# A fused attention and FFN kernel: k's elu in one VectorE step, the low half of x on GpSimd, y transposed in pairs, another start

## What was changed

- BP holds its 64 columns twice. Before, each copy was its own product; now one product of 128 columns reads B twice by a broadcast.
- The first chunk of x is loaded as the third transfer of SyncE's queue, where ACT's queue had it second.
- A buffer of zeros is multiplied seven times on TensorE before anything else; nothing reads the result.
- y is transposed two tiles of 128 tokens at a time.
- k's elu is one DVE step, as q's was; ACT then adds 1.
- The low half of x is subtracted by GpSimd from the copy of x in SBUF, where DVE read PSUM; x's banks are released by ACT's copies, k's by the one DVE step.
- The lists of jobs of all engines are put in another order, of which only pieces are shown.

```diff
+            sp.dma_start(x_in[0][:], x_v[0]).then_inc(x_loaded[0], 16)
             sp.dma_start(wqkv_in[:, 0:2, :], tiled(W_qkv)[:, 0:2, :]).then_inc(ld_qkv[0], 16)
...
-            def y_transpose(m, b, t):
-                sp.wait_ge(s_yw, 2 * m + t // 2 + 1)
-                wait(sp, gu_ps, TT * (m - 2) + t + 1)
-                sp.dma_start_transpose(yqT[b][:, :, t * P:(t + 1) * P], yw[:, t, :]).then_inc(yT_in[t], 16)
+            def y_transpose(m, b, g):
+                sp.wait_ge(s_yw, 2 * m + g + 1)
+                wait(sp, gu_ps, TT * (m - 2) + 2 * g + 2)
+                sp.dma_start_transpose(yqT[b][:, 2 * KD * g:2 * KD * (g + 1), :],
+                                       yw[:, 2 * g:2 * g + 2, :].rearrange("p t d -> p (t d)")).then_inc(yT_in[g], 16)
...
-                for i in range(2 * KD):
+                for m in range(KD):
                     for k in range(KD):
-                        last = mm(prep_bank("BP")[:, i * ER1:(i + 1) * ER1], wpT[:, k, (i // 2) * P:(i // 2 + 1) * P],
-                                  b1_in[:, :, k * R:(k + 1) * R], k == 0, k == KD - 1)
+                        last = mm(prep_bank("BP")[:, m * 2 * ER1:(m + 1) * 2 * ER1], wpT[:, k, m * P:(m + 1) * P],
+                                  b1_in[:, :, k * R:(k + 1) * R].unsqueeze(1).to_broadcast([P, 2, E1, R]),
+                                  k == 0, k == KD - 1)
...
-            HEAD_USER = {"xT0": (s_xT, 2, 1), "xT1": (s_xT, 2, 2), "z": (s_zf, 1, 1),
-                         "k0": (s_kphi, 2, 1), "q0": (s_qelu, 2, 1), "v0": (s_kv, 2, 1),
-                         "k1": (s_kphi, 2, 2), "q1": (s_qelu, 2, 2), "v1": (s_kv, 2, 2)}
+            HEAD_USER = {"xT0": (s_xhi, 2, 1), "xT1": (s_xhi, 2, 2), "z": (s_zf, 1, 1),
+                         "k0": (s_kelu, 2, 1), "q0": (s_qelu, 2, 1), "v0": (s_kv, 2, 1),
+                         "k1": (s_kelu, 2, 2), "q1": (s_qelu, 2, 2), "v1": (s_kv, 2, 2)}
...
+            def warm_up():
+
+                pe.wait_ge(s_dconst, 1)
+                for _ in range(7):
+                    mm(ps_dn[:], hw[0][:, 0:P], hw[0][:, 0:512], True, True)
+
             def start_up():
 
                 a1_transposes()
-                x_transposes(0, 0, 0)
                 qkv_transposes(1)
                 zw_product()
+                x_transposes(0, 0, 0)
                 x_transposes(0, 0, 1)
...
+            def phi_k(n, k):
+                act.wait_ge(s_kelu, 2 * n + k + 1)
+                nc.scalar.activation(kphi[:, k, :], kphi[:, k, :], ACT.Identity, bias=one[:]).then_inc(s_kphi, 1)
...
-            act.dma_start(x_in[0][:], x_v[0]).then_inc(x_loaded[0], 16)
...
+            def x_low(n, b, k):
+                pool.wait_ge(s_xhi, 2 * n + k + 1)
+                nc.gpsimd.tensor_tensor(xT[b][1][:, k, :], xTf[b][:, k, :], xT[b][0][:, k, :].bitcast(F32),
+                                        ALU.subtract).then_inc(s_xT, 1)
...
+            V.memset(hw[0][:], 0.0).then_inc(s_dconst, 1)
             V.memset(eps[:], ATTN_EPS).then_inc(s_dconst, 1)
...
-            def x_low(n, b, k):
-                dve.wait_ge(s_xhi, 2 * n + k + 1)
-                V.tensor_tensor(xT[b][1][:, k, :], head_bank(b, f"xT{k}")[:], xT[b][0][:, k, :].bitcast(F32),
-                                ALU.subtract).then_inc(s_xT, 1)
...
-            def elu_k(n, k):
+            def elu_k(n, b, k):
                 o = kphi[:, k, :]
                 dve.wait_ge(s_exp, 4 * n + 2 * k + 1)
-
-                V.tensor_scalar(o, o, 1.0, 1.0, ALU.subtract, ALU.add).then_inc(s_elu, 1)
-
-            def phi_k(n, b, k):
-                o = kphi[:, k, :]
-                dve.wait_ge(s_elu, 2 * n + k + 1)
-                V.scalar_tensor_tensor(o, head_bank(b, f"k{k}")[:], 1.0, o, ALU.add, ALU.max).then_inc(s_kphi, 1)
+                V.scalar_tensor_tensor(o, o, 1.0, head_bank(b, f"k{k}")[:], ALU.subtract, ALU.max).then_inc(s_kelu, 1)
```

More of the change, by code:

```diff
@@ L150, in adaln_attn_ffn_kernel @@
         unmagic = sb("unmagic", [P, 1])
+        one = sb("one", [P, 1])
         magic = sb("magic", [P, 1])
@@ L193, in adaln_attn_ffn_kernel @@
         x1k = [tile([P, TT, D]) for _ in range(2)]
-        yqT = [tile([P, KD, CH], BF16) for _ in range(2)]
+        yqT = [tile([P, TT * KD, P], BF16) for _ in range(2)]
         gu = tile([P, TT, F2])
@@ L231, in adaln_attn_ffn_kernel @@
         s_ystat, s_yq, s_yw, s_x1k = sem("s_ystat"), sem("s_yq"), sem("s_yw"), sem("s_x1k")
-        yT_in, hT_in = [sem(f"yT_in{t}") for t in range(TT)], [sem(f"hT_in{i}") for i in range(2)]
+        yT_in, hT_in = [sem(f"yT_in{g}") for g in range(2)], [sem(f"hT_in{i}") for i in range(2)]
         s_hw = sem("s_hw")
@@ L379, in start_up @@
                 hid_transpose(2, 1)
+                y_transpose(3, 1, 1)
+                store(1, 1)
+                store(1, 2)
+                hid_transpose(2, 3)
                 store(1, 3)
[L381 to L384, removed]
                 hid_transpose(2, 2)
-                y_transpose(3, 1, 3)
+                load_x(6, 0)
+                y_transpose(4, 0, 0)
+                hid_transpose(3, 0)
@@ L387, in start_up @@
+                store(2, 2)
+                hid_transpose(3, 1)
                 load_x(7, 1)
-                hid_transpose(2, 3)
+                store(2, 3)
+                y_transpose(4, 0, 1)
                 store(2, 0)
[L390 to L394, removed]
+                store(3, 0)
                 store(2, 1)
+                hid_transpose(3, 3)
@@ L436, in start_up @@
                 store(6, 3)
+                store(6, 0)
+                store(7, 0)
                 store(7, 1)
-                store(7, 0)
                 store(7, 2)
@@ L804, in start_up @@
                 y_job(0, 0, 1)
+                qkv_job(2, 0, "k0")
+                qkv_job(2, 0, "q0")
                 spread_scales("sd", OT, OT + KD)
-                qkv_job(2, 0, "k0")
+                qkv_job(2, 0, "v0")
+                x1k_job(0, 0, 0)
+                qkv_job(2, 0, "k1")
+                x1k_job(0, 0, 1)
                 gate_up(0, 0, 0)
-                qkv_job(2, 0, "q0")
-                x1k_job(0, 0, 0)
+                out_job(1, 0)
+                qkv_job(2, 0, "q1")
+                out_job(1, 1)
                 gate_up(0, 0, 1)
-                x1k_job(0, 0, 1)
-                qkv_job(2, 0, "v0")
-                out_job(1, 0)
+                qkv_job(2, 0, "v1")
                 gate_up(0, 0, 2)
-                out_job(1, 1)
-                qkv_job(2, 0, "k1")
+                xa_job(1, 1)
+                x_transposes(3, 1, 0)
+                x_transposes(3, 1, 1)
+                y_job(1, 1, 0)
                 gate_up(0, 0, 3)
[L818 to L822, removed]
+                z_job(3, 1)
                 y_job(1, 1, 1)
-                x_transposes(3, 1, 1)
+                qkv_job(3, 1, "k0")
                 gate_up(1, 1, 0)
-                z_job(3, 1)
-                down(0, 0)
+                qkv_job(3, 1, "q0")
                 x1k_job(1, 1, 0)
@@ L1160, in start_up @@
                 x1_high(0, 1)
+                w1_copy(2)
+                wd_copy(0)
                 x_high(2, 0, 0)
                 x_high(2, 0, 1)
-                w1_copy(2)
-                wd_copy(0)
+                first_inverse(1, 0)
+                y_quantise(0, 0, 0)
+                z_high(2)
+                first_inverse(1, 1)
                 wd_copy(1)
+                exp_of(2, 0, "k0")
+                y_quantise(0, 0, 1)
+                exp_of(2, 0, "q0")
                 sw_copy(0)
-                y_quantise(0, 0, 0)
@@ L1180, in start_up @@
                 silu(0, 0, 0)
+                phi_k(2, 1)
+                x1_high(1, 0)
+                nc.scalar.preload_act_table_set("natural_log_exp_and_others")
+                exp_of(2, 0, "q1")
+                x1_high(1, 1)
+                first_inverse(2, 0)
+                nc.scalar.preload_act_table_set("silu_and_others")
                 silu(0, 0, 1)
-                x1_high(1, 0)
+                x_high(3, 1, 0)
+                x_high(3, 1, 1)
                 silu(0, 0, 2)
-                x1_high(1, 1)
@@ L1206, in start_up @@
-                x1k_copy(1, 1, 1)
-                hid_quantise(0, 3)
-                exp_of(3, 1, "k0")
+                exp_of(3, 1, "k0")
+                y_quantise(1, 1, 1)
+                first_inverse(2, 1)
+                x1k_copy(1, 1, 0)
+                exp_of(3, 1, "q0")
+                x1k_copy(1, 1, 1)
+                hid_whole(0, 1)
+                phi_k(3, 0)
                 nc.scalar.preload_act_table_set("silu_and_others")
@@ L1456, in start_up @@
             def start_up():
+                x_low(0, 0, 0)
+                x_low(0, 0, 1)
                 weight_quantise(0)
@@ L1463, in start_up @@
                 weight_quantise(5)
+                weight_quantise(6)
+                weight_quantise(7)
                 phi_q(0, 0)
-                weight_quantise(6)
```

(200 more changed lines are left out.)

631 lines of the change are left out of this document (284 added, 347 removed).

## The computation

```python
# h = x -> conditioned layer 1 -> linear attention -> residual -> conditioned layer 2 -> quantised FFN -> residual
base = x @ W_base.T;  z = (x @ Wt.T) @ A[idx1].T;  c = base + ((z @ B_w[idx1].T) @ Wp.T) * scaling[idx1]
q, k, v = split(c @ W_qkv.T, 3);  q, k = elu(q) + 1, elu(k) + 1
attn = q * cumsum(k * v, seq) / (q * cumsum(k, seq) + 1e-9)
x = x + attn @ W_out.T * 0.25
y = x @ W2.T + scalings[idx2] * ((x @ A2[idx2].T) @ Bm[idx2].T)
gate, up = split(quant(y) @ quant(w_gate_up).T, 2)        # quant: row maximum / 127, rounded
x = x + quant(silu(gate) * up) @ quant(w_down).T
```

## Where the time went without the edit

| | before |
|---|---|
| median of 3 runs | 322.7 us (322.09 to 322.82) |
| the profiled execution | 319.7 us |
| its span in the trace | 317.9 us |
| TensorE products (PE) busy | 283.2 us, 89% |
| VectorE (DVE) busy | 260.4 us, 82% |
| ScalarE (ACT) busy | 242.4 us, 76% |
| GpSimd (POOL) busy | 193.3 us, 61% |
| last chain by engine: PE, DVE, ACT, POOL, DMA | 37%, 7%, 5%, 3%, 3% |

### Its profile

The page is one execution under the profiler, slowest core; times in us unless marked ns, Lnnn a source line. Parts: engine busy times, 40 slices in busy tenths (PEclk is TensorE's granted clock), DMA queues, the critical chain, the costliest instruction groups (busy, mean ns, idle before and its releaser), DMA issues.

```text
span 317.9 us, 4757 instructions
## 1 busy us (share of the span) xinstructions
PE 283.2 (89%) x1474; PEld 202.2 (64%) x1488; DVE 260.4 (82%) x402; ACT 242.4 (76%) x389; POOL 193.3 (61%) x184
## 2 busy tenths in 40 slices
PE   0999979999998998999999999999998989689843
PEld 0967666677576657765786568666776467348432
DVE  2268869579989989997999799987899899887871
ACT  1434456587799999999899988977899978646993
POOL 1003467753685478486967676749457967684573
PEclk9999999999999999999999999999999999999999
DMA  7962000030000212148005500420124121331212
GB/s 243 328 162 69 0 1 0 2 133 19 17 1 17 44 24 52 26 106 199 0 27 130 130 0 9 93 41 0 27 51 100 27 42 33 99 66 43 76 35 83
DMA packets 44552, 20.30 MB, mean 64 GB/s; under 512 B 32176, under 2 KB 44272, under 8 KB 44528
## 3 DMA queue, kind: packets, MB, share of 16 engines
q1 hardware_dynamic: 43920, 19.42, 24.2%
q10 hardware_dynamic: 608, 0.59, 0.6%
HBM read 8.98 MB, written 4.19 MB: 41 GB/s over the span
## 4 chain that ended last, share of the span: by engine, by line
PE 37%; DVE 7%; issue 5%; ACT 5%; POOL 3%; DMA 3%; SPq 1%; POOLq 0%; DVEq 0%; ACTq 0%
PE ps_front L450 27%; PE ps_gu L450 5%; PE ps_dn L450 2%; ACT shared L976 2%; DMA shared<-yw 1%; PE ps_front L705 1%; DVE shared L1758 1%; DVE hmax L1877 1%; DMA shared<-hw 1%; DVE shared L1871 1%; POOL den L1425 1%; ACT hw L1117 1%; POOL x1T_lo L1436 1%; DVE shared L1898 1%; POOL shared L1454 1%
## 5 line engine op out<-in xcount | busy, mean ns | idle before, releaser
L1441 POOL TENSOR_TENSOR shared<-shared 128x704 f32<-128x704 f32 x32 | 54.0, 1706 | 8.5 <-ACT shared L1094 8.5
L1871 DVE TENSOR_TENSOR shared<-sw_b,ps_gu 128x1408 f32<-128x1408 f32 x30 | 48.4, 1614 | 9.0 <-PE ps_gu L450 8.9
L450 PE MATMUL ps_front<-xT_hi,Wc_hi 128*128 128x512 f32 x96 | 43.8, 456 | 1.1 <-DVE kphi L1788 1.1
L450 PE MATMUL ps_gu<-W1T,shared 128*128 128x512 bf16 (+1 forms) x166 | 37.8, 360 | 5.5 <-DMA shared<-yw 3.1
L450 PE MATMUL ps_front<-xT_lo,Wc_hi 128*128 128x512 f32 x96 | 38.1, 397 | 0.0
L450 PE MATMUL ps_front<-xT_hi,Wc_lo 128*128 128x512 f32 x96 | 38.0, 396 | 0.0
L1432 POOL TENSOR_TENSOR attn<-rcp,num 128x512 f32<-128x512 f32 x16 | 21.4, 1338 | 26.2 <-DVE rcp L1821 26.2
L1094 ACT ACTIVATE shared<-shared,ymax 128x704 f32<-128x704 f32 x32 | 27.6, 879 | 8.6 <-DVE shared L1871 8.3
L1425 POOL TENSOR_TENSOR num<-qphi,kvsum 128x512 f32<-128x512 f32 x16 | 23.6, 1476 | 16.3 <-DVE kvsum L1810 14.2
L450 PEld LDWEIGHTS ps_gu<-W1T,shared 128*128 128x128 bf16 x180 | 16.0, 97 | 26.4 <-issue 7.0
L1454 POOL TENSOR_TENSOR shared<-shared 128x256 f32<-128x256 f32 x32 | 25.5, 805 | 11.1 <-DVE shared L1898 11.1
(11 more groups left out here) (198 smaller groups left out, 759.8 us busy)
## 6 DMA issues: line engine op xcount, KB each, us to landing
out_dram<-shared SPq DMA_DIRECT2D x32, 128.0 KB, 1.9
x_in<-in_x_dram SPq DMA_DIRECT2D x7, 512.0 KB, 4.5
shared<-in_L_ffn_w_gate_up_dram SPq DMA_DIRECT2D x1, 1408.0 KB, 8.7
shared<-in_L_attn_W_qkv_dram SPq DMA_DIRECT2D x3, 256.0 KB, 5.0
shared<-in_L_ffn_w_down_dram SPq DMA_DIRECT2D x1, 704.0 KB, 10.0
x_in<-in_x_dram ACTq DMA_DIRECT2D x1, 512.0 KB, 6.6
shared<-yw SPq DMA_TRANSPOSE x32, 2.3
shared<-hw SPq DMA_TRANSPOSE x24, 2.8
```

The lines of the kernel that those rows point to most:

```text
L450: return nc.tensor.matmul(o, lhsT, rhs, start=start, stop=stop)
L1441: nc.gpsimd.tensor_tensor(gu[:, j, F:F2], gu[:, j, F:F2], gu[:, j, 0:F], ALU.mult).then_inc(s_hid, 1)
L1871: V.tensor_tensor(gu[:, j, :], sw_b[:], gu_bank(m, j)[:, 0:F2], ALU.mult).then_inc(s_gu, 1)
```

## Measured

The kernel now needs 1.5% less time.

| | before | after |
|---|---|---|
| median | 322.6 us (322.09 to 322.82) | 317.76 us (317.16 to 318.05) |
| ratio after to before | | 0.985, 95% interval 0.9831 to 0.9868 |
| span in the trace | 317.9 us | 316.2 us |
| PE, DVE, ACT, POOL busy | 283.2, 260.4, 242.4, 193.3 us | 289.2, 255.0, 256.4, 220.2 us |

The change makes the kernel 1.5% faster, 4.8 us. The traces differ by 1.7 us only: the profiled execution of before, 319.7 us, lies under its own median; the clock granted to TensorE was 0.998 of full speed in it and 0.978 in the trace of after. So the traces are used for the places of gains and losses, and the times for their sizes. A ratio with its interval is worked out from the undisturbed (fast) executions alone, so it can differ from the quotient of the two medians beside it by up to 0.6%.

The account below looks back on a forecast made before the run. The prediction took TensorE to set the pace, busy 38.65 of 40.00 us from 110 to 150, so the gain had to come from its idle time: 322.7 - 2 (start) - 2 (middle and end) = 318.7 us, range 314 to 323.

Parts of the forecast that it names:

- 2 us at the start: First 40 us: W_qkv's transposes and the product after them go ahead of x; 2 us off, an estimate, B's halved product included.
- The idle time of the first 40 us: TensorE's largest idle piece, 9.19 us, most of it before 8.06, when x's transposes begin after a wait for its load.
- The zeros were put down as free: Start: the warm-up products were to fall into time in which TensorE has nothing to do; no size given.
- DVE waits shorten and banks come free earlier; 2 us more: Middle and end: shorter DVE waits and earlier free banks were to take 2 us more off TensorE's idle time.
- The sum of durations: Steady part: DVE loses 20 us of steps, GpSimd gains 22 us, ACT gains sixteen additions, 9.6 us.
- its strongest way to be wrong: Steady part: ACT becomes pace-setter, half its 9.6 us shows, the start gives back 2: 325.5 us; slower had chance 0.17.
- its sum for ACT: From 110 to 150 us: ACT has 2.01 us free and a step there gains 1.2 us, so it fits, barely.
- The paired transposes of y: Transposing y in pairs was to cost about as much latency as it saves issues; no net gain counted.
- ACT's added step alone gives the lead back: Follow-up rival: with the addition of 1 on DVE the time would fall 1 us or more, below 316.8; no chance given.
- GpSimd's added work lengthens the scans: Follow-up rival: with the subtraction on DVE, scans return to about 40 us and the ratio falls below 0.982; no chance given.

## Looking back

### Why the total came out and its two halves did not

**The cause of the gain is the start.** The prediction said 318.7 us, made of 2 us at the start and 2 us from relieved engines in the middle and at the end. The kernel takes 317.76 us. But the new start alone, put into the kernel before, without the products of zeros, took 315.38 us against 320.94 (ratio 0.9818, 0.9787 to 0.985), 5.6 us; and all the rest of the change, with the old start, took 324.6 against 320.94 (1.0111, 1.007 to 1.0153), 3.7 us slower. A gain of nearly three times the forecast was partly given back by a part that was forecast to gain; that the total came within 1 us of the forecast is luck. The two do not add up exactly: their product is 0.993, the whole change has 0.985. The traces show one place where they help each other: from the first z product of chunk 0 to that of chunk 4 the kernel after took 118.9 us, where before took 120.7, before with the new start 120.3 (121.6 without the zeros), and the kernel after with the old start 120.6. The zeros may be another part of that difference, since without them the kernel after took 0.9971 of before (0.9916 to 1.0026).

**The start was mis-sized: 2 us forecast, 5.6 us measured.** The idle time of the first 40 us was read rightly, 9.19 us with most of it ahead of the landing of x, and the work that could go there was named. The size was a guess, though the timeline gave most of it. Before, TensorE's steady work began at 8.06 us with x; the transposes of W_qkv did not wait for x but for their place in the list. In the new order without the zeros it began at 4.83 us, as soon as the first transposes were done: 8.06 - 4.83 = 3.2 us. BP's single product took 0.84 us off a group of 3.62 us. By the first z product the lead was 18.69 - 14.10 = 4.6 us in the traces, and it was still 317.9 - 314.0 = 3.9 us at the end. In the kernel before, whose TensorE was busy 97% of its middle, a lead at the start passed to the end nearly whole.

**The zeros were put down as free, and that is all that was shown.** They fill time in which TensorE has nothing to do, as forecast. With them the eight products with A1T, which make ZW, took 1.13 us instead of 1.92, but in the kernel before TensorE then waited 1.44 us for x, and the times with and without them, 0.980 and 0.9818, can't be told apart.

**The step that failed: "DVE waits shorten and banks come free earlier; 2 us more".** The sum of durations held: 19.4 us were taken off DVE, 22.0 us came to GpSimd, 11.4 us to ACT (9.6 forecast, as the addition takes 711 ns and not 600). But in place of 2 us less the rest of the change took 3.7 us more with the old start, a part of which may be a lower mean granted clock (0.983 against 0.990 of before beside it). Two things ate the gain, and a third only looks as if it did.

- DVE did not get its 19.4 us. Its busy time fell by 260.4 - 255.0 = 5.4 us only. The two scans took 47.6 us instead of 39.9, the two Newton steps of the reciprocal 24.1 instead of 22.1, the rounding of y 9.2 instead of 7.6; the steps that read PSUM kept their lengths (qphi 677 and 678 ns).
- ACT became the fullest engine in the middle: from 110 to 150 us it was busy 38.94 us of 40.00 after, 39.60 with the old start, while TensorE fell from 38.65 to 36.52 and 36.39. That ACT might become the pace-setter was what the prediction named as its strongest way to be wrong. What its sum for ACT left out were three table loads of 1.28 us that the new list brings, since it leaves the table of silu in place ahead of an exponential. With one load in their place TensorE was busy 37.51 us of the 40, and the stretch between the first z products of chunks 4 and 5 fell from 35.83 to 33.50 us (33.12 before), so in the traces the loads are 2.3 of the 2.7 us lost there; but the kernel with the old start went only from 1.0111 to 1.0078 of before, and the intervals overlap, so the time doesn't confirm it.
- The last stretch, from chunk 7's z product on, took 86.2 us after and 83.7 before. The clock granted to TensorE was 0.92 in it after and 0.99 before, and TensorE was busy 70.6 us instead of 66.1 with as many products (388 and 389). In the other traces the length goes with the clock too: 84.8 us at 0.97 with the lists of before, 84.4 at 0.98 and 85.5 at 0.96 with the new ones. So these 2.6 us are not shown to be a loss of the new lists; without them the two spans would differ by 4.3 us instead of 1.7, near the 4.8 of the medians. Why the clock fell isn't shown: executions of the kernel before had mean clocks from 0.977 to 0.998, those of the kernel after from 0.978 to 0.992.

The paired transposes of y cost nothing that can be seen: TensorE's waits for transposed y fell from 3.5 to 1.5 us in all. They were not tried alone either.

**The rivals.** That ACT's added step alone gives the lead back found no support: with the addition of 1 on DVE the kernel after was 2.0% slower, not faster, though that run loads DVE with 12.2 us as well. That GpSimd's added work lengthens the scans fell: with the subtraction on DVE they still took 46.8 us. What remains is the new lists as a whole, with the moved steps and the paired transposes in them. Within them DVE can't do without its relief, yet the lists of before, with all that work on DVE, run the stretch between chunks 4 and 5 faster (33.1 us). With the old start and one table load the rest of the change still took 0.8% more than before (322.4 against 320.15 us); which moves in the lists lose that isn't settled, as neither the lists nor the moved steps were tried one by one in the kernel before.

### What to carry to other kernels

When TensorE is near its limit in the middle, look at where its steady work begins: a list that waits for a late load first holds up work whose data is there, and the difference of the two start times in the timeline is a first estimate of the gain (3.2 us here, of 4.6 at the first z product). Moving work from one full engine to others can be worth much less than the moved durations (here 19.4 us were moved and the engine's busy time fell by 5.4): look at what the freed engine's other instructions do beside the new ones, and whether the receiving engine has a free stretch where the work falls. When a list is reordered around functions of different tables, look for table loads that no line of the list asks for. Before a longer stretch is put down to a list, compare the granted clock of the two traces in it.

### What the runs showed of the hardware

DVE's instructions with SBUF operands alone can take twice as long beside GpSimd. A scan of 512 columns takes 1.22 us by itself; in the kernel after one took 2.52 us while two GpSimd instructions ran, the second of which took 2.18 us instead of some 1.3. Another scan started ahead of the GpSimd instruction and took its 1.19 us, and the GpSimd instruction took 2.12 us instead of some 1.3:

```profile
222.30 1.69 POOL L1459 TENSOR_TENSOR shared<-shared 128x704 f32<-128x704 f32 x1 [1.59 <-ACT shared L1093]
222.55 2.52 DVE L1832 TENSOR_TENSOR_SCAN kvsum<-keep,kv 128x512 f32<-128x512 f32 x1
...
223.96 2.18 POOL L1429 TENSOR_TENSOR xT_lo<-xTf,xT_hi 128x512 fp32r<-128x512 f32 x1
...
236.05 1.19 DVE L1832 TENSOR_TENSOR_SCAN kvsum<-keep,kv 128x512 f32<-128x512 f32 x1
236.21 2.12 POOL L1443 TENSOR_TENSOR den<-qphi,ksum 128x512 f32<-128x512 f32 x1 [1.16 <-DVE ksum L1820]
```

Every scan of over 1.8 us in this trace had a GpSimd instruction under way when it started. The Trainium skill, "SBUF — State Buffer", section "Who interferes with whom", says that a DVE instruction with two SBUF inputs contends with a GpSimd instruction that reads SBUF, and that the order of issue decides which of them waits. The traces agree: the scans read two SBUF operands, and the engine that started second is the one with the long instruction.

A table load takes 1283 ns in every trace, and the compiler puts one ahead of a function whose table isn't in place. In the kernel after it put a load each ahead of an exponential, a logarithm and an exponential, where one preload of a set with both served all three. The Trainium skill, "ScalarE: Activation LUTs", section "What ACT_TABLE_LOAD costs", gives about 1283 ns for the load, which agrees, and a drain of about 1380 ns beside it, which isn't seen: the exponential behind the load at 122.43 us started at 123.73.

The granted clock reads 1.00 in the first 8 us of every trace, yet the eight products of A1T took 1.92 us there when TensorE had done little before them, and 1.07 to 1.13 us behind 3.17 us of products of zeros. Near the end of the kernel after, the granted clock fell to 0.52 for 5 us, most of the time at the lower level of 1.2 GHz, after a stretch in which TensorE was busy 5.77 of 10 us; in the trace of before TensorE was busy 8.60 us from 260 to 270 and 2.38 from 270 to 275, and the clock read 1.00 in both. The kernel after:

```profile
260.00:270.00 10.00, 5.77 (x31) 3.55 (x32) 9.67 (x17) 7.48 (x14) 5.82 (x8) 0.90 0.27 64
270.00:275.00 5.00, 5.00 (x21) 3.48 (x20) 2.91 (x4) 2.74 (x6) 4.57 (x4) 0.52 0.23 56
```
